# Second attention of a two-layer block: its steps dealt to other places and engines

**Trace summary.** One profiled execution on the slowest core, in us unless ns is written; L12 is line 12 of the kernel. 1 busy time (PEld: TensorE's weight loads), 2 busy tenths in 40 slices (PEclk: granted clock), 3 DMA queues, 4 the chain that ended last, 5 costly groups with the idle time before them and its releaser, 6 DMA issues. The chain is left out here.

```text
span 1025.1 us, 20336 instructions
## 1 busy us (share of the span) xinstructions
PE 803.8 (78%) x6966; PEld 561.4 (55%) x6979; DVE 649.8 (63%) x1621; ACT 415.4 (41%) x1146; POOL 316.7 (31%) x535
## 2 busy tenths in 40 slices
PE   7899533799999999981877697795874326999996
PEld 4799423466666666651755475574653214555553
DVE  3468577453535444414635976877888594888887
ACT  2433131233333333331379766575520053444443
POOL 0200100344445444433445734264000000444441
PEclk9999765799999999995989968798665656999998
DMA  4000072166565643223592506000000201344441
GB/s 155 6 2 1 15 253 96 32 156 177 135 151 108 154 104 48 49 32 90 79 168 50 66 3 94 2 3 1 3 2 2 98 16 62 108 123 126 131 127 41
DMA packets 65114, 78.66 MB, mean 77 GB/s; under 512 B 20838, under 2 KB 54758, under 8 KB 64774
## 3 DMA queue, kind: packets, MB, share of 16 engines
q1 hardware_dynamic: 56006, 64.83, 24.3%
q0 software_dynamic: 9024, 12.71, 7.2%
HBM read 57.66 MB, written 11.74 MB: 68 GB/s over the span
## 5 line engine op out<-in xcount | busy, mean ns | idle before, releaser
L873 PE MATMUL ps<-e_w,e_xgt 128*128 x376 | 159.8, 549 | 1.4 <-ACT e_xgt L924 1.4
L1568 ACT ACTIVATE a_e<-ps,a_nmax 128x128 f32<-128x128 f32 (+1 forms) x256 | 104.3, 420 | 79.6 <-DVE a_nmax L1614 79.4
L1888 POOL TENSOR_TENSOR e_wb<-e_staged,one 128x768 bf16<-128x768 f32 x44 | 64.6, 1467 | 132.4 <-PE ps L1980 132.4
L822 POOL DMA_INDIRECT e_total<-e_y,e_ids x47 | 75.6, 1608 | 77.3 <-DMA e_total<-e_y,e_ids 41.3
L1614 DVE TENSOR_REDUCE a_nmax<-ps 128x2 f32<-128x256 f32 (+1 forms) x128 | 65.3, 553 | 52.1 <-PE ps L1429 50.7
L1441 PE MATMUL ps<-ident,a_e 128*128 128x128 f32 x384 | 65.9, 318 | 36.7 <-ACT a_et L1591 35.5
L1027 DVE COPY e_id_back<-ps 128x2 f32<-128x2 f32 x47 | 7.5, 159 | 136.2 <-PE ps L852 136.2
L873 PEld LDWEIGHTS ps<-e_w,e_xgt 128*128 128x128 f32 x376 | 68.8, 193 | 41.0 <-issue 38.7
L894 PE MATMUL ps<-e_w,e_ht 128*128 x376 | 89.5, 381 | 1.3 <-ACT e_ht L933 0.8
L814 POOL DMA_INDIRECT e_xg<-e_rows,e_ids x47 | 49.1, 1044 | 132.2 <-DVE e_ids L1030 129.1
L2027 ACT ACTIVATE e_sg<-ps 128x512 bf16<-128x512 f32 x96 | 57.3, 597 | 76.7 <-PE ps L1997 65.5
(11 more groups left out here) (273 smaller groups left out, 1658.8 us busy)
## 6 DMA issues: line engine op xcount, KB each, us to landing
e_staged<-in_e_w SPq DMA_DIRECT2D x48, 384.0 KB, 3.0
a_lt<-a_et SPq DMA_DIRECT2D x54, 128.0 KB, 5.6
e_w<-in_e_gate SPq DMA_DIRECT2D x16, 384.0 KB, 3.6
e_w<-in_e_up SPq DMA_DIRECT2D x16, 384.0 KB, 4.9
e_w<-in_e_down SPq DMA_DIRECT2D x16, 384.0 KB, 5.2
a_lt<-a_dqk SPq DMA_DIRECT2D x18, 128.0 KB, 5.3
x<-in_x SPq DMA_DIRECT2D x1, 1024.0 KB, 8.7
e_w<-in_e_gate SPq DMA_DIRECT2D x16, 64.0 KB, 3.5
```

What stands on the lines that cost most here:

```text
L822: pool.indirect_dma_start(out=tables.total[:, :], out_offset=bass.IndirectOffsetOnAxis(ap=ids[:, b:b + 1], axis=0), in_=y[:, b % 2, :], in ...
L873: last = pe.matmul(k.ps[:, 2 * (b % 2) + m, 0:H0], xgt[:, b % 2, c, :], w[:, bass.ds(expert_of[b] % W0RING, 1), at:at + H0].rearrange("p a ...
L1568: last = act.activation(e[:, at % 2, i, cols], bank[:, cols], ACT.Exp, bias=nmax[:, kind, head + i, t:t + 1], accum_out=den[:, kind, b % 2 ...
L1888: pool.tensor_tensor(self.w[:, j, :], self.staged[:, j, :], self.k.one[:].broadcast_to([P, WCOLS]), ALU.mult)\
```

**Starting point.**

| what | value |
|---|---|
| median of the runs | 1028.21 us |
| the profiled execution | 1026.9 us, span 1025.1 us |
| TensorE matmul busy (share of the span) | 803.8 us (78%) |
| VectorE busy | 649.8 us (63%) |
| ScalarE busy | 415.4 us (41%) |
| GpSimd busy | 316.7 us (31%) |
| maxima of the second attention (L1614) | 128 in 65.3 us, first at 517.1 us, last at 751.0 us |
| idle of ScalarE before the exponents (L1568) | 79.6 us, 79.4 of it ended by the maxima |
| maxima of the last two steps with scores, starts | 745.32 and 750.69 us |
| small triangles (L1351, L1353) on VectorE between them | from 747.06 to 749.73 us |

**Computes.**

```python
s = jnp.einsum('bihd,bjhd->bhij', k, k) * scale          # strictly lower part only
p = e / jnp.where(denom == 0, 1.0, denom)                # softmax rows of s
L = p * beta.transpose(0, 2, 1)[..., None]
A = L + jnp.eye(T, dtype=L.dtype)[None, None]
u = jax.scipy.linalg.solve_triangular(A, v.transpose(0, 2, 1, 3), lower=True)
...
attn = jax.nn.softmax(sc, axis=-1)                       # causal q k scores
o = jnp.einsum('bhij,bhjd->bihd', attn, u).reshape(B, T, HID)
return o @ Wo
```

**Patch.** Numbers are steps counted from the batch's first. The weighing of the output goes from step 36 to 35 and ahead of the inversion in VectorE's order; the projection, whole at the head of TensorE's step 37, becomes two halves at the ends of steps 36 and 37; the sum goes from 37 to 38. The turn of the blocks, one transpose in step 10, becomes two of half the columns in steps 10 and 11, and bringing and scaling go from 11 to 12. The small triangles of the last batch, on VectorE in steps 12 to 15, go to GpSimd, which has those of the other batches already. The turn of the inverse goes from step 23 to 24, the solves from 24 to 31 to 25 to 32, attending from 32 and 33 to 33 and 34. Of the four copies of each solved row VectorE keeps two and ScalarE takes two, ahead of its exponents.

```diff
-        FACTORS, TURN_S, TURN_BLOCKS, S_IN, SCALE_BLOCKS = 9, 10, 10, 11, 11
-        HALVES = {12: range(0, 4), 13: range(4, 8), 14: range(8, 12), 15: range(12, 15)}
+        FACTORS, TURN_S, TURN_BLOCKS, S_IN, SCALE_BLOCKS = 9, 10, (10, 11), 12, 12
...
-        TURN_INVERSE = 23
-        SOLVE = {24 + s: s for s in range(BLOCKS1)}
+        TURN_INVERSE = 24
+        SOLVE = {25 + s: s for s in range(BLOCKS1)}
...
-        ATTEND = {32: FOURS[0:2], 33: FOURS[2:4]}
-        INVERT_DEN, TURN_DEN, OUT_DEN, WEIGH_O, PROJECT, ADD = 32, 33, 34, 36, 37, 37
+        ATTEND = {33: FOURS[0:2], 34: FOURS[2:4]}
+        INVERT_DEN, TURN_DEN, OUT_DEN, WEIGH_O, PROJECT, ADD = 32, 33, 34, 35, (36, 37), 38
...
@@ gpsimd: triangles of every batch
-                    if b == B - 1:
-                        continue
                     pool.wait_ge(scaled, b + 1)
...
@@ tensor: waits for both engines' copies
                     pe.wait_ge(u_out, solved(b, s, part))
+                    pe.wait_ge(u_out_act, solved(b, s, part))
...
-                def project(b):
-                    pe.wait_ge(o_ready, b + 1)
-                    for t in range(TPB):
-                        for c in range(KC):
...
+                def project(b, t):
+                    if t == 0:
+                        pe.wait_ge(o_ready, b + 1)
+                    for c in range(KC):
...
-                    if due(step, PROJECT) >= 0:
-                        project(due(step, PROJECT))
                     if step < PAIRS:
                         scores(step // PAIRS1, step % PAIRS1)
...
                         turn_s(due(step, TURN_S))
+                    for t in range(TPB):
+                        if due(step, PROJECT[t]) >= 0:
+                            project(due(step, PROJECT[t]), t)
...
@@ scalar
+                def out_u(b, s, part):
...
+                    for g in range(2, 4):
+                        to = u[rows, t, :, :].rearrange("p (a g) (z d) -> p g a z d", g=4, d=HD)[:, g, some, 0:4:3, :]
+                        last = act.activation(to, k.ps[BLOCK * g:BLOCK * (g + 1), bank_of(part),
...
+                    last.then_inc(u_out_act, done_by(b))
+
+                act.wait_ge(u_zeroed, 1)
                 for step in range(LAST):
+                    for b, row in events(step - 1, SOLVE):
+                        for part in parts(b):
+                            out_u(b, row, part)
...
@@ vector
+                    some = slice(HB * half, HB * (half + 1))
+                    dve.transpose(blk[:, :, some].rearrange("p r c -> p c r"),
+                                  dg[:].rearrange("p q i t c -> p c (q i t)")[:, some, :]).then_inc(blk_turned, 1)
...
-                    for g in range(4):
+                    for g in range(2):
...
-                    for b, columns in events(step, HALVES):
-                        if b == B - 1:
-                            invert_halves(b, columns)
+                    if due(step, WEIGH_O) >= 0:
+                        weigh_o(due(step, WEIGH_O))
                     for b, steps in events(step, REST):
                         invert(b, steps)
...
-                    if due(step, WEIGH_O) >= 0:
-                        weigh_o(due(step, WEIGH_O))
```

More of the change, by code:

```diff
@@ L1114, in attention1 @@
         v_in = sem("v_in")
-        r_product, r_ready, u_product, u_out = sem("r_product"), sem("r_ready"), sem("u_product"), sem("u_out")
+        r_product, r_ready, u_product = sem("r_product"), sem("r_ready"), sem("u_product")
+        u_out, u_out_act = sem("u_out"), sem("u_out_act")
         o_product, o_ready, den_ready, den_turned, den_out, wo_product, added = (
@@ L1365, in diagonal @@
                     if n == 0 and b >= 1:
-                        pool.wait_ge(blk_turned, b)
+                        pool.wait_ge(blk_turned, 2 * b)
                     for q in range(P // BLOCK):
@@ L1488, in solve_block @@
                             pe.wait_ge(u_out, 16 * b)
+                            pe.wait_ge(u_out_act, 16 * b)
                             pe.wait_ge(o_product, b)
@@ L1502, in attend @@
                         pe.wait_ge(u_out, 16 * (b + 1))
+                        pe.wait_ge(u_out_act, 16 * (b + 1))
                         pe.wait_ge(et_out, 2 * PAIRS1 * (b + 1))
@@ L1523, in turn_den @@
                     last.then_inc(den_turned, 1)
-                def project(b):
-                    pe.wait_ge(o_ready, b + 1)
-                    for t in range(TPB):
-                        for c in range(KC):
-                            last = pe.matmul(k.ps[:, 7, t * C:(t + 1) * C], ot[:, c, t * P:(t + 1) * P], wo[:, c, :],
-                                             start=c == 0, stop=c == KC - 1, skip_group_check=True)
-                    last.then_inc(wo_product, 1)
+                def project(b, t):
+                    if t == 0:
+                        pe.wait_ge(o_ready, b + 1)
+                    for c in range(KC):
+                        last = pe.matmul(k.ps[:, 7, t * C:(t + 1) * C], ot[:, c, t * P:(t + 1) * P], wo[:, c, :],
+                                         start=c == 0, stop=c == KC - 1, skip_group_check=True)
+                    if t == TPB - 1:
+                        last.then_inc(wo_product, 1)
                 pe.wait_ge(const_set, 13)
@@ L1592, in out_e @@
                            .then_inc(et_out, 1)
+                def out_u(b, s, part):
+                    t, q = s // 4, s % 4
+                    rows = slice(BLOCK * q, BLOCK * (q + 1))
+                    act.wait_ge(u_product, solved(b, s + 1, part))
+                    some = slice(places(b, part)[0] // 2, (places(b, part)[-1] + 1) // 2)
+                    for g in range(2, 4):
+                        to = u[rows, t, :, :].rearrange("p (a g) (z d) -> p g a z d", g=4, d=HD)[:, g, some, 0:4:3, :]
+                        last = act.activation(to, k.ps[BLOCK * g:BLOCK * (g + 1), bank_of(part),
+                                                       256 + 2 * some.start * HD:256 + 2 * some.stop * HD]
+                                              .rearrange("p (a z d) -> p a z d", z=2, d=HD), ACT.Copy)
+                    last.then_inc(u_out_act, done_by(b))
+                act.wait_ge(u_zeroed, 1)
                 for step in range(LAST):
+                    for b, row in events(step - 1, SOLVE):
+                        for part in parts(b):
+                            out_u(b, row, part)
                     done = due(step, OUT_DEN)
@@ L1630, in factors, with turn_blocks @@
                                       ALU.mult).then_inc(s_ready, 1)
[L1632 to L1638, removed]
+                def turn_blocks(b, half):
+                    if half == 0:
+                        dve.wait_ge(diag_out, 8 * (HN // 2) * (b + 1))
+                        if b >= 1:
+                            dve.wait_ge(d_done, b)
+                    some = slice(HB * half, HB * (half + 1))
+                    dve.transpose(blk[:, :, some].rearrange("p r c -> p c r"),
+                                  dg[:].rearrange("p q i t c -> p c (q i t)")[:, some, :]).then_inc(blk_turned, 1)
                 def bring_s(b):
@@ L1647, in scale_blocks @@
                 def scale_blocks(b):
-                    dve.wait_ge(blk_turned, b + 1)
+                    dve.wait_ge(blk_turned, 2 * (b + 1))
                     dve.wait_ge(s_in, b + 1)
@@ L1689, in invert @@
                             link(last)
[L1691 to L1700, removed]
                 def right_side(b, s, part):
@@ L1762, in _ @@
                             right_side(b, row, part)
-                    if due(step, TURN_BLOCKS) >= 0:
-                        turn_blocks(due(step, TURN_BLOCKS))
+                    for half in range(2):
+                        if due(step, TURN_BLOCKS[half]) >= 0:
+                            turn_blocks(due(step, TURN_BLOCKS[half]), half)
                     if due(step, S_IN) >= 0:
```

**After the run.** The kernel now needs 1.1% less time.

| what | before | after |
|---|---|---|
| median of the runs | 1028.72 us (1027.62 to 1030.53) | 1016.3 us (1011.05 to 1020.26) |
| ratio, 95% interval | | 0.9888 (0.9862 to 0.9914) |
| profiled execution, span | 1026.9 us, 1025.1 us | 1017.75 us, 1015.6 us |
| first maxima of the second attention to its last sum | 517.06 to 807.07 us: 290.0 | 519.39 to 800.99 us: 281.6 |
| idle of ScalarE before the exponents | 79.6 us | 58.0 us |

The runs after lie further apart than those before, and the mean granted clock of TensorE goes with them: 0.887 in the run of 1011.05 us, 0.870 at 1014.84, 0.863 at 1017.75, 0.862 at 1020.26. The profiled execution is one of the slower ones. Of the 9.5 us that its span lost, 8.4 lie in the second attention.

A forecast was written before the change was run, and what follows sets the result against it. No engine is full in the second attention; what delays the next maxima sets each step. Savings of 7.5 + 2 + 3 + 3.5 + 3 + 2 = 21 us from 1028.72 us gave 1007 us, range 999 to 1019.

The forecast's parts named there:

- The projection: Second attention: weighing earlier and projection halves behind the scores save 3.8 us twice, 7.5 us, plus 2 us in the tail.
- The triangles: Last batch's small triangles, 2.7 us of 5.4 us between maxima, leave VectorE; GpSimd must end before the inversion: 3 us.
- Copying the solved rows on two engines: Tail: 0.5 us in each of seven rounds, 3.5 us; 24 solve steps among the scores: 3 us in all.
- the way to end slower: ScalarE's copies queue behind exponents, 0.7 us per solve step (17 us); triangles cost 5 us more; near 1041 us; slower 0.08.
- The halved turn and the later inverse: Second attention: halved turn of the blocks and later turn of the inverse only even out steps: 2 us.
- the rest of the kernel would move along unchanged: Outside the changed parts: the rest should move along unchanged, with no term in the sum.

**Why the prediction was right in direction and too large in size.**

The forecast was 1007 us, and the kernel took 1016.3 us: faster, as forecast, but by 12 us and not by 21. The main cause of the gain is that the projection no longer stands between one step's scores and the next. Put alone into the kernel before, with the earlier weighing, it took 1016.91 us against 1028.24, 11.3 us, of which 7.6 lie in the second attention by the profiles. The second cause, nearly as large there, is the last batch's small triangles leaving VectorE: alone 1021.14 us, 7.1 us. Both together took 1011.71 us against 1027.65, 15.9 us, no less than the whole change gains. Term by term:

- The projection was put at 9.5 us. Alone it made the second attention 7.6 us shorter (290.0 to 282.4 us), so the term was about right, a little large. The other 3.5 us of its 11.3 lie behind the second attention, in code that the change doesn't touch, and came with a clock of 0.81 in place of 0.50 there. That clock was 0.81 too with the copies alone in the kernel before, and 0.50 in the change without ScalarE's copies, so by these profiles it isn't the projection's merit but luck. Inside the term, more was won and more was paid than said. The step with the projection fell from 9.0 to 2.9 us in the change, and the eight multiplications took 2.06 us in place of 3.78, because they ran at full clock. But the step with the weighing grew from 3.6 to 4.2 us, and with the projection alone three later solve steps took 13.0 us in place of 10.1, at a lower clock. The forecast took the 3.78 us as fixed, and it has the weighing two steps earlier, where it is one. Why the clock is full now isn't shown: ahead of the first projection TensorE had waited 3.11 us, but at the second the clock had fallen before that wait began, and with the projection alone half of the second one still ran at the low clock.
- The triangles were put at 3 us and gave 7.1 (7.2 in the second attention). The term was undersized because a wait for GpSimd was set against it. With the triangles alone on GpSimd the last of them ended at 747.35 us and VectorE went on at 747.45 us, so the wait was escaped by 0.1 us, which is luck. Three of the last steps with scores went from 15.7 to 9.3 us; before, two of them ran at a clock of 0.50, and now all run at full clock.
- Copying the solved rows on two engines was put at 6.5 us, 3.5 in the tail (the steps behind the last scores) and 3 among the scores. This is the step that failed. The tail came out a little better than said: with the copies alone in the kernel before, the stretch from the last turn of the inverse to the last denominators shrank from 23.8 to 19.75 us. Among the scores there is a loss that outweighs it: with the copies alone the stretch from the first to the last maxima grew from 233.6 to 243.8 us, and the kernel took 1030.14 us (ratio 1.0038, 1.0016 to 1.0061). In the change itself the loss is likely: without the copies it took 1012.25 us in place of 1016.3, with intervals that overlap. ScalarE, which had 2.5 us of work per step, comes to its copies only after the exponents and copies of the step before, and TensorE waited 0.63, 0.85 and 0.95 us for them in three successive solve steps. In the third of these steps its clock fell, and the solve steps went from 3.2 to 5.05 us at a clock of 0.50; with all copies on VectorE the same steps stayed at full clock. The forecast named this as the way to end slower, at 0.7 us per solve step. In its sum it only lowered the gain for it, from the 10.8 us that VectorE was to be spared (24 times 0.45) to 3, where there was a loss; a fall of the clock is in neither.
- The halved turn and the later inverse were put at 2 us. Taken together with the later scaling they gave nothing: the change without ScalarE's copies (1012.25 us) is no faster than projection and triangles alone (1011.71 us). Two costs were overlooked. Scaling a step later starts GpSimd a step later, and VectorE waits for it in the first batch, 1.79 us in the change and 2.12 us in the change without ScalarE's copies. And the third batch's last solve and attending now lie behind the scores, where VectorE waited 2.08 us for them. With scaling put back at step 11 in the change without ScalarE's copies, the first of these waits was gone, its step took 2.91 us in place of 5.16, and the kernel took 1008.03 us. So the later inverse was probably worth its 2 us or more, and the later scaling lost it.
- That the rest of the kernel would move along unchanged held only in sum. In the profiled pair, 8.4 of the 9.5 us lie in the second attention; ahead of it 2.3 us were lost and behind it 3.4 won.

Not settled: what decides in which steps the clock is low, in the solves and behind the second attention. It moved from kernel to kernel, also where ScalarE copies nothing, and each kernel has one profile; the mean clock of the four runs after goes from 0.862 to 0.887 as their time goes from 1020.26 to 1011.05 us.

**What to carry to other kernels.**

Where a loop passes one item from engine to engine, a long job that stands ahead of the item in a queue holds up the whole loop; put behind it and cut to the slack of a step, it costs little, as the projection did here (a step of 9.0 us fell to 2.9, the step ahead of it grew by 0.6). A copy moved to an engine that is idle on average still waits behind that engine's long jobs, so look at where in the step it comes free, and split such a copy only where the engine has little else to do, as here in the tail, where a round of the solve fell from 2.6 to 1.96 us. When steps are dealt anew, follow each moved step to the engine that it starts, and to what falls behind the end of the loop. And when a part is tried alone, see where in the profile its gain lies before it is put down to that part.

**What the runs showed of the hardware.**

A busy TensorE isn't at once a fast one. In the change's first solve its granted clock was 0.50 from 603.5 to 627.1 us while it was busy in the whole stretch, and from about 629 us the same kinds of multiplications ran at full clock (a group of 32 took 0.44 us, before it 0.62). The window of the profile after around that change:

```profile
612.00:630.60 18.60, 18.60 (x421) 14.36 (x420) 8.40 (x27) 11.21 (x46) 11.35 (x33) 0.55 0.36 60
```

With the new copies and their wait ahead of the exponents in ScalarE's program, the load of its table went from 514.79 us, ahead of the first maxima (517.06), to 520.78 us, behind them (519.39), and the second step grew from 4.48 to 6.10 us. The Trainium skill, ScalarE: Activation LUTs, section What ACT_TABLE_LOAD costs, gives the load itself about 1283 ns, the same for every set; the trace agrees with 1.28 us for this one. It is 1.28 us at both places; what differs is whether the engine would have been waiting anyway.

Copies of 32 x 64 and 32 x 32 elements out of PSUM cost the same on both engines: 205 ns in the mean on ScalarE and 203 ns on VectorE, 80 on each.
